# A two-layer decoder on one core: expert rows by indirect transfers through device memory instead of 0/1 products

**Profile.** How to read it: one execution, slowest core, us unless ns; L and a number is a source line. 1 busy time by engine, 2 the same in 40 slices (tenths; PEclk the granted TensorE clock), 3 DMA queues, 4 the chain that set the end, 5 groups by cost and what they waited for, 6 DMA issues and landing times.

```text
span 2040.7 us, 31406 instructions
## 1 busy us (share of the span) xinstructions
PE 1571.3 (77%) x12800; PEld 1154.1 (57%) x12800; DVE 1500.9 (74%) x3025; ACT 900.4 (44%) x1849; POOL 145.6 (7%) x124
## 2 busy tenths in 40 slices
PE   5568888888887675887948688888888877579786
PEld 3447766777765443444435577677676654345443
DVE  2797888888876688557377878888878667983654
ACT  4444555545554441341563445545545445114334
POOL 0110000000000101000002010000000001100000
PEclk9787999999998785988978689999999988769888
DMA  3000000000000000000000000000000000000000
GB/s 131 21 1 1 1 1 1 1 1 1 1 1 1 9 1 0 1 1 1 2 21 1 1 1 2 1 1 1 1 1 1 1 1 0 1 1 1 1 1 22
DMA packets 11343, 12.23 MB, mean 6 GB/s; under 512 B 1856, under 2 KB 10816, under 8 KB 10944
## 3 DMA queue, kind: packets, MB, share of 16 engines
q1 hardware_dynamic: 11200, 10.22, 1.6%
HBM read 8.12 MB, written 2.10 MB: 5 GB/s over the span
## 4 chain that ended last, share of the span: by engine, by line
DVE 48%; PE 35%; ACT 13%; issue 2%; SPq 1%; DMA 0%; DVEq 0%
PE PS L696 7%; DVE arena L1578 7%; DVE arena L1508 5%; PE PS L870 5%; PE PS L898 3%; PE PS L427 2%; DVE stats L1200 2%; DVE arena L1327 2%; DVE arena L1426 2%; ACT arena L1068 2%; PE PS L652 2%; DVE arena L1480 2%; PE PS L888 2%; DVE arena L1322 2%; DVE arena L1484 2%
## 5 line engine op out<-in xcount | busy, mean ns | idle before, releaser
L1177 ACT ACTIVATE arena<-PS 128x512 f32<-128x512 f32 x256 | 133.7, 626 | 260.1 <-PE PS L870 260.1
L1614 DVE SCALAR_TENSOR_TENSOR arena<-PS,arena 128x128 f32<-128x128 f32 x224 | 63.5, 343 | 165.5 <-PE PS L898 165.5
L696 PE MATMUL PS<-arena 128*128 128x128 f32 (+1 forms) x1024 | 156.3, 319 | 35.5 <-DVE arena L1467 35.5
L696 PEld LDWEIGHTS PS<-arena 128*128 128x128 f32 x1024 | 152.0, 235 | 40.6 <-DVE arena L1508 40.6
L1508 DVE SCALAR_TENSOR_TENSOR arena<-PS,consts 128x512 f32<-128x512 f32 x256 | 160.0, 675 | 3.9 <-PE PS L721 3.9
L844 PE MATMUL PS<-arena 32*128 32x256 f32 x1024 | 100.3, 524 | 55.7 <-DVE arena L1578 46.3
L1578 DVE TENSOR_REDUCE arena<-PS 128x8 f32<-128x2048 f32 x64 | 142.1, 2284 | 0.6 <-DVE arena L1569 0.4
L1658 POOL TENSOR_TENSOR arena<-arena 128x512 f32<-128x512 f32 x64 | 78.1, 1238 | 832.4 <-DVE arena L1419 832.4
L1096 ACT ACTIVATE arena<-PS 128x512 f32<-128x512 f32 x64 | 38.2, 597 | 220.1 <-PE PS L699 220.1
L870 PE MATMUL PS<-arena 32*128 32x256 f32 x1024 | 104.8, 408 | 15.3 <-ACT arena L1177 8.4
L844 PEld LDWEIGHTS PS<-arena 32*128 32x128 f32 x1024 | 62.8, 251 | 92.0 <-DVE arena L1578 76.2
(11 more groups left out here) (248 smaller groups left out, 3884.7 us busy)
## 6 DMA issues: line engine op xcount, KB each, us to landing
weights<-w_pack SPq DMA_DIRECT2D x1, 3592.0 KB, 11.5
x_in<-x SPq DMA_DIRECT2D x8, 256.0 KB, 6.2
out<-xs SPq DMA_DIRECT2D x8, 256.0 KB, 2.4
consts<-const_pack SPq DMA_DIRECT2D x1, 1256.0 KB, 13.4
ctx_k<-ctx_tok SPq DMA_DIRECT2D x8, 48.0 KB, 2.2
ctx_t<-ctx_T SPq DMA_DIRECT2D x8, 48.0 KB, 2.4
wctx<-w_ctx SPq DMA_DIRECT2D x1, 192.0 KB, 11.4
bexp<-b_experts SPq DMA_DIRECT2D x1, 64.0 KB, 13.9
```

The lines of the kernel that those rows point to most:

```text
L696: pe.matmul(bank(j, 0)[:, at:end], lhsT=g_A[j][:, h, b], rhs=g_s[j][:, at:end], start=True, stop=True)
L1177: act.activation(m_P[j][:, 4 * (n % 2) + h].rearrange("p k t -> p (k t)"), bank(j, h), ACT.Exp, scale=float(SD) ** -0.5).then_inc(*S[f"m_e ...
L1614: i = v.scalar_tensor_tensor(acc, in0=product, scalar=weight, in1=acc, op0=ALU.mult, op1=ALU.add)
```

**Old kernel.**

| | before |
|---|---|
| median of 3 runs | 2043.5 us (2038.65 to 2043.69) |
| profiled execution: time, span | 2042.48 us, 2040.7 us |
| mean granted PE clock | 0.879 |
| busy: PE, DVE, ACT, POOL | 1571.3, 1500.9, 900.4, 145.6 us |
| chain that ended last: DVE, PE, ACT, issue | 48%, 35%, 13%, 2% |
| transfers: packets, bytes, share of 16 engines in the hardware queue | 11343, 12.23 MB, 1.6% |
| all L618 matmuls fall in `gather`, L629 in `scatter`, L635 in `combine`, L1426 in `add_up` | |

**Computes.**

```
scores = softmax(x @ Wg.T); rw, sel = top_k(scores, 2); rw /= rw.sum(-1)
x_sorted = x repeated twice, sorted by (sequence, expert)
trunc, mask = the last CAP rows of each expert's run, where they exist
xe = x_sorted[trunc] * mask                          # (E, b, CAP, 128)
q, k = swish(xe @ Wq.T), swish(xe @ Wk[e].T);  v = xe @ Wv[e].T
g = log_sigmoid(xe @ Wf[e].T) / 8;  slot = 1 - exp(g)
o = gsa_chunk(q, k, v, slot, g)                      # masked products, a softmax over 64 slots
resort = zeros.at[trunc].add(o * mask)
out = sum over the two choices of rw * resort[back to token order]
return rms_norm(out) @ Wo.T
```

**Change tried.** Two tables in device memory are added, each with one row of 128 floats for every slot of every expert of every sequence: `sent` (inputs) and `made` (outputs). Both are filled with zeros at the start of the launch (17 transfers each). After routing, DVE works out the row of each of a token's two choices; POOL sends every token's row to its two places in `sent` by 32 indirect transfers a round, and SP loads an expert's rows back, in slot order, for steps 2 to 14; PE only turns them. Steps 0 and 1 and step 15 still use the 0/1 product. SP stores an expert's outputs of steps 0 to 14 in `made`; POOL fetches them in token order by 16 indirect transfers for each pair of items, and they are weighed and added once for each item: on POOL for the first pair, on DVE for the second, at the end of the steps. Step 15 returns by product into PSUM and is added there. The sum of an item now lies with tokens in the partitions, so PE turns it before the last normalisation. Semaphores are renamed and shared in many places with no change of order; this is left out.

```diff
-                for it in items:
-                    v.memset(g_acc[it], 0.0)
...
                 for j in sides:
                     keep_tokens(now, 0, j)
-                for j in sides:
-                    v.wait_ge(*S["g_weighted"].at(now, nth(0, j)))
+                rows_of_tokens(now)
+                for j in sides:
                     place(1, j).then_inc(*S["g_place"].up(now))
                 for g in steps:
                     expert_step(now, g)
-                outputs(now, STEPS - 1)
-                for j in sides:
-                    add_up(now, STEPS - 1, j)
+                outputs(now, LAST)
+                for j in sides:
+                    it = item(LAST, j)
+                    v.wait_ge(*S[f"g_back{it // 2}"].at(now, 16 * 2 * TOPK * TILES))
+                    v.tensor_tensor(g_rows[it], g_rows[it], over(row_w[:, :, it * TILES:(it + 1) * TILES], 3, D),
+                                    ALU.mult).then_inc(*own.next())
+                    v.wait_ge(*own.all())
+                    v.tensor_tensor(g_acc[it], g_rows[it][:, 0]..., g_rows[it][:, 1]..., ALU.add).then_inc(*own.next())
+                v.wait_ge(*own.all())
+                for j in sides:
+                    acc = g_acc[item(LAST, j)]
+                    v.wait_ge(*S["g_combined"].at(now, j + 1))
+                    v.tensor_tensor(acc, bank(j, 2), acc, ALU.add).then_inc(*S["g_sum1"].up(now))
...
+            def rows_of_tokens(now):      # 12 small DVE operations on tables of 128 or 256 columns, and 2 reductions
...
             (DVE, expert_step)
                     v.tensor_tensor(g_qd[j], g_ok[j], g_dec[j], ALU.mult).then_inc(*S["g_qd"].up(now))
-                    if g:
-                        add_up(now, g - 1, j)
...
-                for j in sides:
-                    if g + 2 < STEPS:
-                        v.wait_ge(*S["g_weighted"].at(now, nth(g + 1, j)))
-                        place(g + 2, j).then_inc(*S["g_place"].up(now))
+                if g + 2 == LAST:
+                    for j in sides:
+                        place(LAST, j).then_inc(*S["g_place"].up(now))
...
             (PE, gather)
+                    if FIRST <= g < LAST:
+                        pe.wait_ge(*S[f"g_loaded{j}"].at(now, 16 * (g - FIRST + 1)))
+                        for b in range(IB):
+                            mm = pe.transpose(bank(j, 3)[:, b * CAP:(b + 1) * CAP], g_xr[j][:, b], ident)
+                    else:
...                          # as before: two products for each sequence
             (PE, expert_step)
-                if g:
-                    for j in sides:
-                        combine(now, g - 1, j)
-                if g + 1 < STEPS:
-                    scatter(now, g + 1)
+                if g + 1 == LAST:
+                    scatter(now)
...
             (ACT, expert_step)
-                if g + 1 < STEPS:
-                    keep_scatter(now, g + 1)
+                if g + 1 == LAST:
+                    keep_scatter(now)
...
             (PE, the end of the expert layer)
+                turn_sum(0)
+                turn_sum(1)
+                sum_squares(0)
+                turn_sum(2)
+                turn_sum(3)
+                sum_squares(1)
+                sum_squares(2)
+                sum_squares(3)
...
             (SP)
+                for g in steps:
+                    if g:
+                        store_rows(now, g - 1)
+                    if FIRST <= g + 2 < LAST:
+                        load_rows(now, g + 2)
...
             (POOL)
+            def fetch_rows(now, p, done):
+                for j in sides:
+                    pool.wait_ge(*S[f"g_stored{j}"].at(now, 16 * done))
+                for it in (2 * p, 2 * p + 1):
+                    for t in tiles:
+                        for k in range(TOPK):
+                            n = it * TILES + t
+                            pool.indirect_dma_start(
+                                out=g_rows[it][:, k, t], out_offset=None, in_=made,
+                                in_offset=bass.IndirectOffsetOnAxis(ap=row_no[:, k, n:n + 1], axis=0),
+                                bounds_check=ROWS, oob_is_err=False).then_inc(*S[f"g_back{it // 2}"].up(now, 16))
...
-                for g in steps:
-                    weigh(now, g)
+                send_rows(now)
+                fetch_rows(now, 0, EXPERTS)
+                for it in (0, 1):
+                    add_rows(now, it)
+                weigh(now)
+                fetch_rows(now, 1, LAST)
```

More of the change, by code:

```diff
@@ L39 @@
 SETS = QUADS * IB
+ROWS = B * EXPERTS * CAP
+FIRST, LAST = 2, STEPS - 1
+CLEARS = 2 * ROWS // P // 16 + 1
 F32 = mybir.dt.float32
 BF16 = mybir.dt.bfloat16
+U32 = mybir.dt.uint32
 ALU = mybir.AluOpType
@@ L64 @@
            ("no_self", HALF * T)]
-_CONSTS += [("bo", D), ("s_bv", D), ("m_bv", D), ("m_bg", EXPERTS)]
+_CONSTS += [("rows", ITEMS * TILES * EXPERTS), ("bo", D), ("s_bv", D), ("m_bv", D), ("m_bg", EXPERTS)]
 def _places(widths):
@@ L82 @@
 RISES = {
[L83 to L92, removed]
@@ L93 @@
-    4, "s_kv": 4, "s_scores": 4, "s_exp": 4, "s_PT": 4, "s_PT_kept": 4, "l_made": 4, "m_q_made": 4, "m_k_made":
-    4, "m_q_kept": 4, "w_made": 8, "m_wT": 4, "m_wT_kept": 4, "m_k_kept": 4, "m_bias": 4, "m_acc": 4,
+    "x_loaded": 64, "ctx_loaded": 128, "x_free": 4, "g_sent0": 256, "g_xe": 32, "g_loaded0": 208, "g_loaded1":
+    208, "g_o": 32, "g_stored0": 240, "g_stored1": 240, "g_sent1": 256, "x_kv": 8, "x_made": 24, "stored": 64,
+    "xT_made": 24, "xT_kept": 24, "k_made": 12, "q_made": 12, "a_sq": 4, "q_kept": 8, "sums_made": 12, "v_made":
@@ L95 @@
+    32, "g_qdT": 32, "g_qdT_kept": 32, "g_sT": 32, "g_T": 32, "g_Tm": 32, "g_ov": 32, "g_oT_kept": 32,
+    "g_turned": 32, "g_weighted": 2, "g_scatter": 2, "g_scatter_kept": 2, "g_combined": 2, "g_sum0": 2,
+    "g_accT": 4, "g_out_sq": 4, "g_sum1": 2, "g_onT": 4, "s_q": 4, "s_scores": 4, "s_exp": 4, "turned": 8,
+    "s_PT_kept": 4, "l_made": 4, "w_made": 8, "m_wT_kept": 4, "m_k_kept": 4, "m_bias": 4, "m_acc": 4,
     "m_v_made": 2, "m_v_kept": 2, "m_Q": 2, "m_K": 2, "m_max_scores0": 8, "m_max_scores1": 8, "m_max_read0": 8,
@@ L195, in build @@
         tick = sb("tick", [1, 1])
+        zero = sb("zero", [P, D])
+        row_keep = sb("row_keep", [P, ITEMS, TILES * EXPERTS])
+        row_at = sb("row_at", [P, ITEMS, TILES * EXPERTS])
+        row_pick = sb("row_pick", [P, TOPK, ITEMS, TILES * EXPERTS])
+        row_sum = sb("row_sum", [P, TOPK, ITEMS * TILES])
+        row_w = sb("row_w", [P, TOPK, ITEMS * TILES])
+        row_no = sb("row_no", [P, TOPK, ITEMS * TILES], U32)
+        sent = nc.dram_tensor("sent", [ROWS, D], F32).ap()
+        made = nc.dram_tensor("made", [ROWS + P, D], F32).ap()
         PS = ctx.enter_context(nc.psum_tensor("PS", [P, 8, BANK], F32))
@@ L282, in nth, with of_expert @@
             return 2 * g + j + 1
+        def of_expert(dram, now, g, j):
+            n = now.round * ITEMS * IB + item(g, j) * IB
+            return dram[0:ROWS].rearrange("(n e s) d -> n e s d", e=EXPERTS, s=CAP)[n:n + IB, g % EXPERTS].rearrange(
+                "b s d -> s b d")
         al = Arena(items)
@@ L315, in build @@
         g_acc = al(TOK)
+        g_rows = al(TOPK, TILES, D)
+        slots = arena[:, :, al.at:al.at + TILES * EXPERTS]
         g_slot = al(TILES, EXPERTS)
@@ L329, in build @@
         g_Pw = al(TILES, CAP)
-        g_PwT = al(3, TOK)
+        g_PwT = al(TOK)
         g_o = al(IB, P)
+        g_xr = al(IB, D)
         g_xe = al(IB, CAP)
@@ L402, in load_context, with clear, load_rows, store_rows @@
                                  ).then_inc(*S["ctx_loaded"].up(now, 16))
+            def clear():
+                sp.wait_ge(S["zero_made"].sem, 1)
+                for rows in (sent, made):
+                    every = rows.rearrange("(p r) d -> p r d", p=P)
+                    for at in range(0, every.shape[1], 16):
+                        n = min(16, every.shape[1] - at)
+                        sp.dma_start(every[:, at:at + n], over(zero[:], 1, n)).then_inc(S["cleared"].sem, 16)
+            def load_rows(now, g):
+                for j in sides:
+                    sp.wait_ge(*S[f"g_sent{g // EXPERTS}"].at(now, 16 * 2 * TOPK * TILES))
+                    sp.wait_ge(*S["g_xe"].at(now, nth(g - 1, j)))
+                    sp.dma_start(g_xr[j], of_expert(sent, now, g, j)).then_inc(*S[f"g_loaded{j}"].up(now, 16))
+            def store_rows(now, g):
+                for j in sides:
+                    sp.wait_ge(*S["g_o"].at(now, nth(g, j)))
+                    sp.dma_start(of_expert(made, now, g, j), g_o[j]).then_inc(*S[f"g_stored{j}"].up(now, 16))
             load_x(Now(0))
             load_context(Now(0))
+            clear()
             for r in range(ROUNDS):
@@ L594, in experts @@
                             mm = pe.matmul(o, lhsT=K("ones")[:, 0:P], rhs=sel[:, t + 1], start=False, stop=True)
-                    mm.then_inc(*S["g_count"].up(now))
```

(120 more changed lines are left out.)

113 lines of the change are left out of this document (61 added, 52 removed).

**Effect.** Run time went up by 2.2%.

The changed kernel takes 2085.93 us (median; 2084.58 to 2088.49) against 2042.54 us before: a ratio of 1.0217, 95% interval 1.0202 to 1.0231. It is slower by 43 us, above the range given.

What follows compares the result with a forecast made beforehand. The prediction took DVE to set the pace in a middle step. Its terms summed as 2043.5 - 18 + 12 + 7 + 6 = 2050 us, range 2026 to 2080.

Steps and rivals of the forecast that it cites:

- The steps gain what DVE no longer adds: Middle steps of the expert loop: without its two sums DVE gains 0.6 us a step, 18 us over 30 steps.
- a new wait: Before the mask in a middle step: DVE, 1.2 us earlier, waits for the first half of L721's matmuls.
- The clock takes back 0.4 us a step: Expert steps: PE idles before L709, `gather` shrinks before L684, so L721 or L696 sometimes runs at low clock; 12 us in all.
- The end of the stage costs 2.5 us of work and 3 us of waiting for the second fetch a round: Stage end: second pair weighed, added and turned, 2.5 us a round; waiting for 16 indirect transfers, 3 us a round.
- The tables of rows cost about 1 us a round at the start: Start of each round: `rows_of_tokens` adds about 1 us, counted within the 7 us term.
- the zero fill is hidden: Start of the launch: filling the tables with zeros should be done before the first sending.
- -18, +12, +7 and +6 us: Whole kernel: steps' gain, clock's loss, stage-end work with `rows_of_tokens`, and waiting for the second fetch.
- The chances leaned to slower: Whole kernel: chances given were faster 0.33, same 0.22, slower 0.45.
- the clock holding: Whole kernel: clock holds and fetch hides, 18 us less 7 remain, near 2032 us; chance of faster 0.33.

**Why the prediction was wrong.**

The main cause of the outcome: the change takes work from PE that nobody waited for, PE's clock falls in the emptied stretches, and matmuls that DVE waits for run at 1.2 instead of 2.4 GHz. With useless matmuls put back in both places from which the change took PE's work, the returning of rows and the collecting of an expert's tokens, and with every transfer left in place, the kernel fell from 2085.9 to 2035.4 us, below the 2041.9 us that the kernel before took beside it.

Point by point; a step is one turn of the expert loop, and a round has 16 of them:

- *The steps gain what DVE no longer adds, 1.2 us less 0.6 us of a new wait, so 0.6 us a step and 18 us in all.* Right, a little low. With the removed PE work filled in again, the 15 intervals between the steps of each round take 398.8 and 398.5 us against 410.9 and 409.7 us before: 23.3 us gained. Steps alike in their clock agree: without a slowed group they went from 26.2 to 25.3 us, with one from 27.8 to 26.9 us. The new wait was 0.3 us a step (10.3 us over 32 steps), not 0.6.
- *The clock takes back 0.4 us a step, 12 us in all.* This is the step that failed: the mechanism was right, its size was not. Between the changed kernel and the one with both fillings the same intervals differ by 27.8 and 27.4 us, 55.2 us in all or 1.84 us a step, more than twice the gain. The prediction named both places and set a small average on them. Filling the place of the return products alone gave 34 us of the whole time, filling that of the collecting products another 16 us. By the steps of the profiled executions the two are 27.0 and 28.2 us; these executions lay 5.3 us above and 5.7 us below their medians, so the split between the two places is rough and their sum is 50 to 55 us.
- *Why the size was missed.* The estimate took one slowed group now and then. In the changed kernel, the time from PE's turn of the decayed softmax (`g_qd`) to the end of the products behind it was over 3.9 us in 20 of 28 middle steps, where it was 3.84 us in each before; and the pair of matmul groups before the softmax went from 5.21 to 6.23 us on average. The trace of before had the warning in it: steps of 26.2 us and of 27.8 us stood side by side in it with the same instructions, and the difference was one group at the low clock. The two rows below this list show it. That is 1.6 us for a single slow group, four times the estimated average. The prediction read one step and its windows, not the spread between steps.
- *The end of the stage costs 2.5 us of work and 3 us of waiting for the second fetch a round, 11 us in both.* Near: 12.4 us more from the last outputs to the layer norm. The 3 us of waiting were an allowance for which no row gave a price, so that they fitted was luck. The 16 fetches are issued 1.30 us apart, 1.0 us of POOL each, and land 2.6 us after the start of their issue (median); DVE waited 3.30 and 3.05 us for the last. The spacing sets the pace: 16 times 1.30 us is the 21 us that the prediction had counted for them, and the storing ahead of them and the last landing come on top. The Trainium skill ("DMA: Bandwidth & Descriptors", Anatomy of one DMA) gives about 2.0 us of fixed cost for a transfer issued by GpSimd. The 2.6 us measured here are somewhat more, and POOL's own 1.0 us is part of them.
- *The tables of rows cost about 1 us a round at the start; the zero fill is hidden.* Near: step 0 of the first round began 0.2 us later in the trace although the routing before it ran 0.8 us earlier, so 1.0 us was lost there, and in the second round 1.8 us at the same place. The zero fill (17 transfers for the two tables together, not for each) was hidden: the first sending waited for the table of rows.
- *The sum.* The forecast added -18, +12, +7 and +6 us. In the profiled executions the 41.9 us of span are -23.3 us in the steps, +55.2 us for the clock, +12.4 us at the ends of the stages and -2.4 us elsewhere. All but the clock's term lie within 6 us of the forecast.
- *The chances leaned to slower* for the right reason, but with a term of 12 us for the clock the range ended at 2080 us. The other way that the prediction named, the clock holding, was put near 2032 us; the kernel with both fillings took 2035.4 us.

The two rows, from the trace of before: the first of the pair of groups before the softmax, in the step from 322.91 to 349.14 us and in that from 377.00 to 404.77 us.

```profile
330.85 1.97 PE L696 MATMUL PS<-arena 128*128 128x128 f32 x16 [1.11 <-DVE arena L1467]
...
384.94 3.52 PE L696 MATMUL PS<-arena 128*128 128x128 f32 x16 [1.11 <-DVE arena L1467]
```

The Trainium skill ("TensorE: Matmul & The Clock Gate", Part 1: The HAM clock gate) says that the low clock is the default and that activity releases it. The traces agree: in the changed kernel PE busy for 0.49 of 3.30 us was followed by 3.80 us at a granted clock of 0.50.

**What to carry to other kernels.**

Work that nobody waits for can still earn its time on TensorE, by keeping the clock up for matmuls that somebody does wait for: here useless matmuls were worth 50 us of 2086. Before taking such work out of a kernel whose matmuls alternate with another engine, look at what PE will do in the emptied stretch, and compare equal steps of the trace: two step lengths with the same instructions, here 26.2 and 27.8 us, give the price of the low clock. And a change that empties PE is easily tried with a filling of useless matmuls, which separates what it saves from what the clock takes.

**What the runs showed of the hardware.**

Less work on PE made a kernel slower, with no transfer added: with PE's return products of the kernel before cut to a rest, 2051.3 us against 2041.9. More useless work made one faster: 2085.9 to 2035.4 us. The low clock can move within a loop: with that cut the time from PE's turn of the decayed softmax to the end of the products behind it grew from 3.84 to 5.43 us, over all 28 middle steps, while the groups before the softmax fell from 5.21 to 4.31 us. No slowing of the steps by 52 MB of transfers instead of 12 MB, or by 128 indirect transfers, can be seen: with useless matmuls filled in, steps alike in their clock were 0.9 us shorter than before the change. DVE was rid of 1.2 us of adding and waited 0.3 us for PE at the mask, which leaves little for the transfers to have cost.
